# A graph-attention kernel: the edge one-hot of the attention stage made by one comparison on VectorE

**Trace summary.** One profiled execution on the slowest core, in us unless ns is written; L12 is line 12 of the kernel. 1 busy time (PEld: TensorE's weight loads), 2 busy tenths in 40 slices (PEclk: granted clock), 3 DMA queues, 4 the chain that ended last, 5 costly groups with the idle time before them and its releaser, 6 DMA issues.

```text
span 3034.4 us, 70091 instructions
## 1 busy us (share of the span) xinstructions
PE 2843.5 (94%) x18353; PEld 2296.5 (76%) x18353; DVE 2222.4 (73%) x5843; ACT 1722.6 (57%) x3463; POOL 1886.9 (62%) x1901
## 2 busy tenths in 40 slices
PE   5759999999999988999999989999999899999998
PEld 4657766767677757888888878888888777777776
DVE  5248887878888855666666656666666699999998
ACT  2437877778788863444444434444444366666666
POOL 1057654545555207777777767777777677777775
PEclk9979999999999998999999999999999999999999
DMA  8975655555555427787888768878788688788886
GB/s 264 374 227 158 174 156 157 163 149 166 158 163 162 125 73 207 227 233 227 232 232 234 217 192 236 235 226 232 227 233 230 180 219 219 218 219 218 219 218 168
DMA packets 552626, 619.50 MB, mean 204 GB/s; under 512 B 70802, under 2 KB 445128, under 8 KB 552370
## 3 DMA queue, kind: packets, MB, share of 16 engines
q1 hardware_dynamic: 438808, 467.67, 51.7%
q0 software_dynamic: 61936, 124.72, 17.0%
q10 hardware_dynamic: 51744, 25.70, 2.8%
HBM read 411.58 MB, written 206.21 MB: 204 GB/s over the span
## 4 chain that ended last, share of the span: by engine, by line
PE 43%; POOL 31%; issue 15%; DMA 5%; ACT 3%; DVE 1%; POOLq 1%; SPq 1%; ACTq 0%; DVEq 0%
POOL rows_b L1383 30%; DMA hs_table<-hs_out 4%; PE bank L984 4%; PE bank L1486 4%; PE bank L1494 3%; PE bank L1478 3%; PE bank L1003 3%; PE bank L995 3%; PE bank L1009 3%; PE bank L1013 3%; PE bank L1501 3%; PE bank L1502 3%; PE bank L985 3%; PE bank L989 3%; PE bank L1510 3%
## 5 line engine op out<-in xcount | busy, mean ns | idle before, releaser
L1383 POOL DMA_INDIRECT rows_b<-y_table,idx_b x1416 | 1403.2, 991 | 589.7 <-issue 402.9
L966 POOL DMA_INDIRECT frows_b<-hs_table,fidx_b x472 | 474.1, 1004 | 484.7 <-DVE fpre_b L1161 242.7
L1605 DVE TENSOR_TENSOR pre_b<-bank,rows_b 128x512 f32<-128x512 f32 x354 | 243.0, 686 | 282.0 <-issue 177.7
L1543 ACT COPY agg_b<-bank 128x424 f32<-128x424 f32 x354 | 182.6, 516 | 401.6 <-PE bank L1494 395.1
L1478 PE MATMUL bank<-psi_dst_s,xt_b 128*128 128x128 f32 x2832 | 380.5, 278 | 30.3 <-DMA xt_b<-xT 15.2
L1486 PE MATMUL bank<-z_b,to_slot 128*128 128x128 f32 x2832 | 386.8, 280 | 23.6 <-DVE pre_b L1605 22.6
L1599 DVE TENSOR_SCALAR to_node<-iota_row,dloc_c,invdeg_c 128x128 f32<-128x128 f32 x1416 | 397.8, 356 | 0.0
L1494 PE MATMUL bank<-to_node,m_b 128*128 128x128 f32 x2832 | 375.1, 275 | 2.2 <-ACT m_b L1551 2.2
L1478 PEld LDWEIGHTS bank<-psi_dst_s,xt_b 128*128 128x128 f32 x2832 | 350.1, 194 | 33.0 <-issue 27.7
L1486 PEld LDWEIGHTS bank<-z_b,to_slot 128*128 128x128 f32 x2832 | 346.3, 193 | 35.3 <-issue 27.5
L1551 ACT ACTIVATE m_b<-pre_b 128x512 f32<-128x512 f32 x354 | 222.1, 627 | 261.2 <-DVE pre_b L1605 259.7
(11 more groups left out here) (157 smaller groups left out, 4644.5 us busy)
## 6 DMA issues: line engine op xcount, KB each, us to landing
dl_b<-dloc_d SPq DMA_DIRECT2D x354, 256.0 KB
xt_b<-xT SPq DMA_DIRECT2D x354, 212.0 KB
xT<-xnew_b SPq DMA_DIRECT2D x236, 212.0 KB
y_table<-yrow_b SPq DMA_DIRECT2D x236, 192.0 KB
fdl_b<-dloc_d SPq DMA_DIRECT2D x118, 256.0 KB, 3.8
xt_in<-in_xT SPq DMA_DIRECT2D x98, 256.0 KB, 5.1
hs_table<-hs_out ACTq DMA_DIRECT2D x98, 256.0 KB, 6.8
fx_b<-in_xT SPq DMA_DIRECT2D x118, 212.0 KB, 3.0
```

The costliest lines, as they stand in the source:

```text
L966: nc.gpsimd.indirect_dma_start(frows_b[:, i.slot(AHEAD), k, :], None, hs_table, bass.IndirectOffsetOnAxis(ap=fidx_b[:, i.slot(AHEAD), k:k ...
L1383: nc.gpsimd.indirect_dma_start(rows_b[:, i.slot(UNROLL), k, :], None, table, bass.IndirectOffsetOnAxis(ap=idx_b[:, i.slot(UNROLL), k:k + 1 ...
L1605: v.tensor_tensor(pre_b[:, j.slot(2), :], wide[1][:, 0:K * D], rows_b[:, j.slot(UNROLL), :, :].rearrange("p k d -> p (k d)"), ALU.add).the ...
```

**Timings so far.**

| quantity | before |
|---|---|
| median of 3 runs | 3034.48 us |
| profiled execution, its own time | 3036.34 us |
| its span | 3034.4 us |
| PE busy | 2843.5 us (94%) |
| VectorE (DVE) busy | 2222.4 us (73%) |
| ScalarE (ACT) busy | 1722.6 us (57%) |
| GpSimd (POOL) busy | 1886.9 us (62%) |

**Computes.**

```python
h_src = (x @ W_src).reshape(N, H, D)
h_dst = (x @ W_dst).reshape(N, H, D)
h_src_e = h_src[src]
e = jax.nn.leaky_relu(h_src_e + h_dst[dst], 0.2)
s = jnp.einsum('ehd,hd->eh', e, attn)
m = jax.ops.segment_max(s, dst, num_segments=N)
exp = jnp.exp(s - m[dst])
denom = jax.ops.segment_sum(exp, dst, num_segments=N)
alpha = exp / (denom[dst] + 1e-08)
msg = (h_src_e * alpha[..., None]).reshape(-1, H * D)
out = jax.ops.segment_sum(msg, dst, num_segments=N)
out = out @ W_out + b_out
```

**Modification.** The two ScalarE operations, a square of (partition index minus node number) into `near_b` and a Relu of one minus that square into `fslot_b`, go. A `tensor_scalar` with `is_equal` on VectorE, at the head of its loop body, writes `fslot_b`. It waits for the same transfer of `fdl_b` and for the matmuls that read the buffer's earlier content; ScalarE no longer waits for `fdl_b`, and `near_b` is no longer allocated. The consumer on TensorE and the semaphore that it waits for stay as they were.

```diff
-        near_b = sb("near_b", [WIN, BS])
...
-                if i.live():
-                    act.wait_ge(h_dl_in[i.slot(4)], i.use(4, 1) * 16)
-                    wait(act, h_slot, i.n())
-                    nc.scalar.activation(near_b[:], fdl_b[:, i.slot(4), :], ACT.Square, bias=iota_col[:, 0:1],
-                                         scale=-1.0).then_inc(h_near, 1)
...
                     nc.scalar.copy(fhd_b[:, i.slot(2), :], hd_p[:, 0:BS]).then_inc(h_hdev, 1)
-                    act.wait_ge(h_near, i.n(1))
-                    nc.scalar.activation(fslot_b[:, i.slot(2), :], near_b[:], ACT.Relu, bias=one_col[:, 0:1],
-                                         scale=-1.0).then_inc(h_slot, 1)
...
+                if i.live():
+                    dve.wait_ge(h_dl_in[i.slot(4)], i.use(4, 1) * 16)
+                    wait(dve, h_u, i.n(-1))
+                    v.tensor_scalar(fslot_b[:, i.slot(2), :], fdl_b[:, i.slot(4), :], iota_col[:, 0:1], None, ALU.is_equal).then_inc(h_slot, 1)
                 if m.live():
```

**Estimate beforehand.** TensorE with a short ScalarE stretch was taken to set the attention stage's 7.61 us batch. The sum was 3034.5 + 2 - 0 = 3036.5 us, or 3036 if part hides; forecast 3036.0 us, range 3031 to 3042 us.

**Outcome.** Run time stayed within half a per cent, down by 0.35%.

The kernel after takes 3025.48 us (median of 6 runs, 3023.72 to 3027.15); the kernel before takes 3036.11 us (6 runs, 3033.2 to 3038.48). The ratio is 0.9965 with a 95% interval of 0.9953 to 0.9978: about 10.6 us faster, where no change was forecast.

What follows compares the result with a forecast made beforehand.

Steps and rivals of the forecast that it cites:

- The step that failed: Attention stage, VectorE's four jumps back: TensorE's 2.14 us wait for L1169 only lengthens by 0.5 us, 4 x 0.5 = 2 us.
- The prediction's rival: At each VectorE jump back, one more stall of about 2.3 us: 11 us slower, 3045.5 us; chance of slower 0.20.
- No gain in the steady batch from ScalarE's 1.46 us: Attention batch: removing 0.73 and 0.73 us ahead of L1075, where ScalarE waits for TensorE, gains about nothing.
- VectorE has room for the comparison in the steady batch: Attention batch, before L1169: the 0.50 us comparison fits in VectorE's 0.99 us idle time, leaving about 0.5 us.
- The extra half microsecond at a jump: VectorE's four jumps back in the attention stage: the comparison lengthens each stall by 0.5 us, 2 us in all.

**Why the prediction was wrong.**

**The main cause.** The kernel got faster because the change moved the head of VectorE's loop to another place in the blocks in which its instructions are fetched, not because of what it computes where. Before, VectorE waited twice at each of four jumps back: some 2.3 us for the head of its loop and, four instructions on, another 2.00 to 2.57 us. Between such a jump and the end of its batch VectorE waited for no other engine, so both waits went into the batch. TensorE felt them in two places: over the four jumps it waited 4.4 us before the matmul that sums the messages and 8.5 us before the first matmul of the batch, for VectorE's layer norm step. After, VectorE's second wait is gone, TensorE's two waits are 0 and 7.0 us, and a jump costs 2.2 us less, 8.6 us in all four.

The proof is the two kernels at two places of the loop head each. At the old place the time is 3037.8 us without the change (the kernel before, in 14 later runs) and 3037.6 us with it (the kernel after, with 98 semaphore increments, which do no work of the kernel, ahead of VectorE's loop; ratio to the kernel before 1.0002, 0.999 to 1.0014). At the new place it is 3025.0 us without the change (the kernel before with 30 such increments, and nothing else changed in the attention stage; ratio 0.9959, 0.9945 to 0.9973) and 3025.5 us with it (the kernel after, in the first runs).

**The step that failed.** The prediction took the late arrival of VectorE after a jump as a fixed stall of TensorE (2.14 us in the trace of before) which the extra half microsecond would lengthen: 4 x 0.5 = 2 us more. Measured, the four jumps became 8.6 us shorter. It didn't ask what VectorE's lateness was made of. The timeline of before had a hint: two idle times put down to "issue", right after a jump, with four instructions between them. The second of them went, and came back, with the place of the code alone. The prediction's rival, one added wait of some 2.3 us at each jump and so 11 us slower, was near in kind and size; but it gave no cause for the wait, and had only one of its two signs: a change of the code can take such a wait away as well as add one.

**No gain in the steady batch from ScalarE's 1.46 us: this step held.** The prediction said that ScalarE would only idle longer, as it waits for TensorE anyway. ScalarE idled for TensorE before its first logarithm, and after the change it idles more, 1.02 us per batch and not 0.38 us. The batch takes 7.61 us before and after. With both ScalarE operations put back into the kernel after (their results unused), the time was 3023.2 us (3019.0 to 3025.7), not slower.

**VectorE has room for the comparison in the steady batch: this step held.** The operation takes 0.51 us (0.50 us was forecast from the layer stages), and 0.73 us of the idle time before the layer norm step is left, more than the 0.5 us forecast.

**The extra half microsecond at a jump: there, but 0.4 us.** Where the loop head lies alike, the change lengthens a jump by 9.25 - 8.86 = 0.39 us (the kernel after against the kernel before with 30 semaphore increments, means of four) and by 11.81 - 11.41 = 0.40 us (the kernel after with 98 increments against the kernel before). That is 4 x 0.4 = 1.6 us in place of 2. The operation itself takes 0.49 us there, but the next one starts 0.40 us after it (520.65 and 521.05 us).

**A term that the sum didn't have.** With 335 instructions ScalarE's loop no longer waits for code at its own jumps back, where with 384 it did. The last of these waits, 2.48 us, fell where VectorE's loop is left, and that batch took 8.54 us before and 7.68 us after, 0.9 us less; with ScalarE's work put back into the kernel after it took 8.26 us, so 0.6 us of it came back with ScalarE's loop. The three others lay beside waits of VectorE: at VectorE's first jump in the kernel before ScalarE didn't wait, and the jump took 11.31 us like the others. So apart from the place of VectorE's code the change is worth, by this estimate, 1.6 us lost and 0.6 to 0.9 us gained, no change; the 10 us are those of the code's place.

**A smaller part.** In the profiled execution of before, the batch right after the third jump ran in part at a granted clock of 0.50 and took 9.21 us; the kernel after took 7.52 us there. That is 1.7 us of the difference between the two profiled executions.

The Trainium skill, "Runtime: NRT & Kernel Launch", section "Instruction fetch mechanics", says that a taken branch to a target that is not held any more forces a fetch before execution goes on. The trace agrees for VectorE: in all five kernels traced each of its four jumps is followed by a wait of 1.97 to 2.34 us. The same section of the Trainium skill gives blocks of 16 KiB with 256 instructions, which makes 128 instructions in 8 KiB. The packets on the queue that fetches VectorE's code have 8 KiB (104 packets, 0.85 MB in the kernel before), and the pattern of waits returned after a shift of 30 + 98 = 128 instructions, so here the block is half of that size, and the measurement decides.

**What to carry to other kernels.**

When an engine with a long unrolled loop shows "issue" idle time right after its jump back, that time can be a wait for code, and how often it falls due can depend on where the loop head lies in a block. Here 30 or 98 instructions more ahead of the loop on that engine moved the time by 10.2 / 4 = 2.55 us per jump, with no tie to what the kernel computes. Before crediting a small gain to the work that was moved, move the code alone: a few semaphore increments on the engine, where it idles in the preparation stage, are enough. Here 30 of them were worth as much as the whole change.

**What the runs showed of the hardware that wasn't expected.**

**A second wait for code four instructions after the first.** One block's arrival doesn't bring the next: where the loop head has only four instructions left in its block, the second wait was 2.00 to 2.83 us (eight jumps); where it has, by this count, 4 + 98 = 102 left, there was none at any of twelve jumps. That the next block came while the engine had work is the likely reason; it isn't shown by itself.

**Whose loop stays.** ScalarE's loop of 335 instructions ran through its jumps without a wait, and the loops of 383 and 384 waited 1.95 to 2.48 us at each (8.2 us in 4 times, with the work put back). VectorE's loops of 400 and 431 waited at every jump. If length decides, the limit lies between 335 and 383 for these loops; whether the place in the blocks counts here too is open. The fetch queue's line of the page in the kernel before:

```profile
q14 instruction: 104, 0.85, 0.1%
```

The kernel after has 79 packets there, and the kernel after with ScalarE's work put back 101: fewer fetches and a shorter time are two things here.

**The clock after a long stall.** The granted clock fell to 0.50, the level of 1.2 GHz, just after a long jump. This is the kernel before at its third jump: TensorE's, its weight loads', VectorE's, ScalarE's and GpSimd's busy time (instructions), then the granted clock, the DMA share and GB/s. The first three rows follow each other; the last is the stretch at the lower level alone.

```profile
652.00:656.00 4.00, 2.00 (x16) 1.82 (x16) 3.97 (x8) 2.44 (x5) 0.04 (x1) 1.00 0.43 126
656.00:660.00 4.00, 3.55 (x6) 1.85 (x7) 3.93 (x8) 0.35 (x1) 3.08 (x4) 0.57 0.41 120
660.00:664.00 4.00, 4.00 (x26) 3.17 (x25) 1.54 (x3) 2.94 (x6) 0.90 (x1) 1.00 0.41 115
...
656.50:659.50 3.00, 3.00 (x5) 1.52 (x6) 2.96 (x7) 0.00 (x0) 2.39 (x3) 0.50 0.39 116
```

TensorE was busy for 2.00 of 4 us, then ran at the lower level, then at the full one. The batch after the jump took 9.2 us and not 7.5 us, 1.7 us more, after three of the eight jumps of over 11 us in the profiled executions, and after none of the twelve of some 9 us. It may be part of why the kernels with the second wait spread more (3031.6 to 3048.6 us for the kernel after with its code moved back, 3023.7 to 3027.2 us for the kernel after); that isn't shown.
